# A fused attention, feed-forward and recurrence kernel: other order of work in the two token loops, small loads moved to the front, and the border between attention and the first loop made block-wise

**Profile.** The page is one execution under the profiler, slowest core; times in us unless marked ns, Lnnn a source line. Parts: engine busy times, 40 slices in busy tenths (PEclk is TensorE's granted clock), DMA queues, the critical chain, the costliest instruction groups (busy, mean ns, idle before and its releaser), DMA issues.

```text
span 2698.1 us, 45282 instructions; the slowest of 8 cores (2690.6 to 2698.1 us)
## 1 busy us (share of the span) xinstructions
PE 2272.1 (84%) x14541; PEld 1080.0 (40%) x14541; DVE 1508.2 (56%) x3259; ACT 1760.0 (65%) x2012; POOL 212.6 (8%) x263
## 2 busy tenths in 40 slices
PE   1789999999999999999989657888887778878883
PEld 1442222233233333333323135666565665555551
DVE  3435768566666746666653345555555115656666
ACT  2659788888788888888878556666665114444442
POOL 1240000000000000000000011111111001011010
PEclk9889999999999999999999878989898868888886
DMA  8319000000000020000020433333332703434432
GB/s 190 122 34 141 1 1 1 1 1 1 1 1 1 24 41 8 26 13 20 1 63 3 113 90 93 96 95 95 94 95 64 216 21 87 118 98 114 118 96 77
DMA packets 53835, 166.68 MB, mean 62 GB/s; under 512 B 5223, under 2 KB 5224, under 8 KB 53608
## 3 DMA queue, kind: packets, MB, share of 16 engines
q0 software_dynamic: 24560, 68.60, 14.3%
q1 hardware_dynamic: 29048, 95.18, 10.0%
HBM read 144.28 MB, written 44.04 MB: 70 GB/s over the span
## 4 chain that ended last, share of the span: by engine, by line
PE 59%; DVE 19%; issue 12%; ACT 6%; DMA 2%; DVEq 1%; POOL 0%; ACTq 0%; POOLq 0%; SPq 0%
PE psA L734 10%; PE psB L712 9%; PE psB L745 7%; PE psB L746 7%; PE psB L694 5%; PE psB L1473 4%; DVE BIG L1403 3%; PE psA L426 3%; PE psA L1781 3%; DVE SCR L1236 2%; PE psB L1756 2%; DVE SCR L1407 2%; DMA BIG<-ind 2%; DVE WA L1382 1%; PE psA L1108 1%
## 5 line engine op out<-in xcount | busy, mean ns | idle before, releaser
L778 ACT ACTIVATE BIG<-psA,negC 128x1024 bf16<-128x1024 f32 x1024 | 1124.5, 1118 | 205.1 <-PE psA L734 203.3
L745 PE MATMUL psB<-BIG,WA 128*128 128x512 bf16 x1024 | 392.9, 384 | 24.2 <-DVE SCR L815 23.7
L734 PE MATMUL psA<-BIG,WA 64*128 64x512 bf16 x2048 | 402.1, 389 | 9.1 <-ACT BIG L778 3.4
L746 PE MATMUL psB<-BIG,WA 128*128 128x512 bf16 x1024 | 391.4, 382 | 0.0
L734 PEld LDWEIGHTS psA<-BIG,WA 64*128 64x128 bf16 x2048 | 100.6, 93 | 451.3 <-issue 451.3
L823 DVE RECIPROCAL SCR<-SCR 64x128 f32<-64x128 f32 x256 | 231.9, 929 | 5.3
L1145 ACT ACTIVATE SCB<-SCR 128x1024 bf16<-128x1024 f32 x96 | 101.2, 1054 | 148.0 <-DVE SCR L1236 101.2
L1764 ACT ACTIVATE WA<-psB,isig 128x512 bf16<-128x512 f32 x64 | 43.7, 682 | 233.0 <-PE psB L1756 233.0
L842 DVE CAST BIG<-psB 128x512 bf16<-128x512 f32 x66 | 45.6, 692 | 213.1 <-PE psB L694 213.1
L745 PEld LDWEIGHTS psB<-BIG,WA 128*128 128x128 bf16 x1024 | 100.4, 98 | 160.7 <-issue 71.8
L1473 PE MATMUL psB<-BIG 128*128 128x256 bf16 x1024 | 152.0, 313 | 14.5 <-ACT BIG L1539 14.5
(11 more groups left out here) (264 smaller groups left out, 3116.8 us busy)
## 6 DMA issues: line engine op xcount, KB each, us to landing
SCR<-bet POOLq DMA_DIRECT2D x64, 512.0 KB, 6.7
SCR<-x SPq DMA_DIRECT2D x56, 512.0 KB, 4.2
xres<-SCR SPq DMA_DIRECT2D x32, 512.0 KB, 2.6
SCR<-xres SPq DMA_DIRECT2D x32, 512.0 KB, 4.0
xout<-SCR SPq DMA_DIRECT2D x32, 512.0 KB, 2.8
m_d<-BIG SPq DMA_DIRECT2D x3, 2048.0 KB, 7.7
BIG<-m_d POOLq DMA_DIRECT2D x3, 2048.0 KB, 11.7
BIG<-wq POOLq DMA_DIRECT2D x4, 1024.0 KB, 34.0
```

Of the source, the lines that this page charges most:

```text
L734: ins = t.matmul(psA[:, (n % 2) * 1024 + a * 512:(n % 2) * 1024 + (a + 1) * 512], latT[a * 64:(a + 1) * 64, kt * 128:(kt + 1) * 128], qTp[ ...
L745: t.matmul(psB[:, 0:512], LAv[:, kt, 64:192], p[:, 0:512], start=(kt == 0), stop=(kt == NKT - 1))
L746: t.matmul(psB[:, 512:1024], LAv[:, kt, 0:128], p[:, 512:1024], start=(kt == 0), stop=(kt == NKT - 1)).then_inc(S["at_pv"], 1)
L778: s.activation(PT[:, (n % 4) * 1024:(n % 4 + 1) * 1024], psA[:, (n % 2) * 1024:(n % 2 + 1) * 1024], AF.Exp, bias=negC[:, n // NKT:n // NKT ...
```

**Timings so far.**

| | us |
|---|---|
| median of 3 runs | 2699.72 |
| lowest run | 2698.22 |
| the profiled execution, its own time | 2699.66 |
| its span (slowest core) | 2698.1 |
| PE busy | 2272.1 (84%) |
| ACT busy | 1760.0 (65%) |
| DVE busy | 1508.2 (56%) |
| granted TensorE clock, mean of the core | 0.923 |

**Computes.**

```python
def ref(x):                                    # x: (8, 4096, 1024) float32
    x = x + attention(_ln(x))                  # 8 heads of 256, keys and values from a latent of 64
    x = x + ffn(_ln(x))
    x = x + recurrence(_ln(x))                 # h = h @ A.T + x_t @ B.T ; y = h @ C.T, A, B, C spectrally normalised
    x = x + ffn(_ln(x))
    return x

def ffn(xf):
    gates_c = calibrate(xf @ cluster_sigs.T); ci = argmax(gates_c)       # 8 clusters
    gates_t = calibrate(xf @ sigs.T)                                     # 64 tiles
    li = argmax(gates_t of cluster ci); tile = ci * 8 + li
    comp = tanh(gelu(xf @ compress_w1 + b1) @ compress_w2 + b2)          # 256, then 2 values
    hh = relu(comp @ spline_w1[tile] + spline_b1[tile])
    mag = hh @ spline_w2[tile] + spline_b2[tile]
    y = xf + mag * directions[tile] * output_scale
    return layernorm(y) * gamma + beta
```

**Patch.** It does not add or remove computation; it changes where things stand. In the front, the three small constant loads are issued ahead of the large weight loads on the same queue, the weight product `pe_wqp` is gathered in steps 6 and 7, and the projection of six blocks moves one step later. At the border, `x` is loaded for the first two token groups without waiting for the last normalisation of attention, the output projection waits only for the query blocks it reads, and the last block's normalisation is done on VectorE after the first group's first pieces. In both loops `pe_scores` is split in two (`pe_cw` comes later), `dve_z` and `dve_route1` are split in two, and the order of items within a pass is another one on TensorE, ScalarE and VectorE.

```diff
-        PROJ = {7: 0, 8: 1, 9: 2, 10: 3, 11: 4, 12: 5, 14: 6, 16: 7}
-        WQ_STEP = {4: (0, 1), 5: (2, 3), 6: (4, 5), 7: (6, 7)}
+        PROJ = {8: 0, 9: 1, 10: 2, 11: 3, 12: 4, 13: 5, 14: 6, 16: 7}
+        WQ_STEP = {6: (0, 1, 2, 3), 7: (4, 5, 6, 7)}
...
             g.dma_start(out=idn_b[:], in_=I["idn"]).then_inc(S["id_ld"], 16)
+            pool_setup_loads(g)
             g.dma_start(out=wkn, in_=I["wku"]).then_inc(S["wk_ld"], 16)
...
             g.dma_start(out=WKVB, in_=I["wkvT"]).then_inc(S["kv_ld"], 16)
-            pool_setup_loads(g)
...
-                if n in N_OF:
+                if n in N_OF and N_OF[n][0] < NST - 1:
                     dve_norm(v, *N_OF[n])
...
                 y.dma_start(out=gam_t, in_=I["gam"]).then_inc(S["gb_ld"], 16)
-                y.wait_ge(S["at_ov"], NOV * NST)
...
             for g in range(3):
+                if app == 0 and g == 2:
+
+                    y.wait_ge(S["at_ov"], NOV * NST)
                 load(g)
...
             if q:
                 t.wait_ge(S["m_v"], 8 * q)
-                t.wait_ge(S["ge_a"], 2 * q)
...
             ins.then_inc(S["sc_p"], 1)
+
+        def pe_cw(t, app, g):
+            q = app * NG + g
+            t.wait_ge(S["tr_a"], 2 * q + 2)
+            if q:
+                t.wait_ge(S["ge_a"], 2 * q)
             for mc in range(2):
...
-            if g == 0 and a == 0:
-                t.wait_ge(S["at_ov"], NOV * NST)
+            if g % 2 == 0 and a == 0:
+                t.wait_ge(S["at_ov"], NOV * (2 * g + 4))
...
@@ def pe_tail0(t): @@
                 if ok(k + 1):
                     pe_wo(t, k + 1, 0)
-                if 0 <= k - 2 < NG:
+                if ok(k - 2):
                     pe_p1(t, k - 2, 0)
                     pe_p1(t, k - 2, 1)
+                    pe_p1(t, k - 2, 2)
+                if ok(k):
+                    pe_cw(t, 0, k)
                 if ok(k + 1):
                     pe_wo(t, k + 1, 1)
-                if ok(k):
-                    pe_comp(t, 0, k)
-                if 0 <= k - 2 < NG:
-                    pe_p1(t, k - 2, 2)
+                if ok(k - 1):
+                    pe_tr3(t, k - 1)
+                if ok(k - 2):
                     pe_p1(t, k - 2, 3)
                 if ok(k - 1):
-                    pe_tr3(t, k - 1)
-                if ok(k):
+                    pe_xb(t, k - 1, 0)
+                if ok(k):
+                    pe_comp(t, 0, k)
                     pe_oht(t, 0, k)
+                if ok(k - 1):
+                    pe_xb(t, k - 1, 1)
+                if ok(k):
                     pe_spl(t, 0, k)
                 if ok(k - 1):
-                    pe_xb(t, k - 1, 0)
+                    pe_xb(t, k - 1, 2)
+                if ok(k + 1):
+                    pe_tr2(t, 0, k + 1)
                 if ok(k):
                     pe_dirs(t, 0, k, 0)
                 if ok(k - 1):
-                    pe_xb(t, k - 1, 1)
+                    pe_xb(t, k - 1, 3)
                 if ok(k):
                     pe_dirs(t, 0, k, 1)
-                if ok(k - 1):
-                    pe_xb(t, k - 1, 2)
-                if ok(k + 1):
-                    pe_tr2(t, 0, k + 1)
-                if ok(k - 1):
-                    pe_xb(t, k - 1, 3)
...
@@ def act_tail0(s): @@
                 if ok(k):
                     act_tanh_s(s, 0, k)
-                    act_gelu(s, 0, k)
...
                 if ok(k - 1):
                     act_apply_c(s, k - 1)
-                if ok(k):
-                    act_tanh_c(s, 0, k)
...
+                    act_tr3(s, k - 1)
+                if ok(k):
+                    act_gelu(s, 0, k)
...
                     act_xb(s, k - 1, 0)
+                if ok(k):
+                    act_tanh_c(s, 0, k)
...
                 if ok(k - 1):
                     act_xb(s, k - 1, 3)
+                if ok(k):
+                    act_sq_y(s, 0, k, 0)
+                    act_sq_y(s, 0, k, 1)
...
@@ def dve_tail0(v): @@
             for k in range(-1, NG + 2):
+                if k == 0:
+                    for j in range(10):
+                        dve_norm(v, NST - 1, j)
...
                 if ok(k + 1):
                     dve_x2(v, 0, k + 1, 0)
-                if ok(k):
-                    dve_route1(v, 0, k)
                 if ok(k - 1):
                     dve_lnc(v, k - 1)
-                if ok(k + 1):
-                    dve_x2(v, 0, k + 1, 1)
+                if ok(k):
+                    dve_route0(v, 0, k)
                 if ok(k - 1):
                     dve_nbc(v, k - 1)
                 if ok(k):
-                    dve_cp(v, 0, k)
+                    dve_route1(v, 0, k)
+                if ok(k + 1):
+                    dve_x2(v, 0, k + 1, 1)
...
                 if ok(k):
+                    dve_cp(v, 0, k)
                     dve_oht(v, 0, k)
...
@@ def pe_tail1(t): @@
                 if ok(k + 1):
                     pe_ys(t, k + 1, 1)
                 if ok(k):
-                    pe_comp(t, 1, k)
+                    pe_cw(t, 1, k)
                 if ok(k + 2):
                     pe_step(t, k + 2, 1)
                     pe_step(t, k + 2, 2)
                 if ok(k):
+                    pe_comp(t, 1, k)
                     pe_oht(t, 1, k)
                 if ok(k + 2):
                     pe_step(t, k + 2, 3)
                 if ok(k):
                     pe_spl(t, 1, k)
+                if ok(k + 1):
+                    pe_tr2(t, 1, k + 1)
+                if ok(k):
                     pe_dirs(t, 1, k, 0)
-                if ok(k + 1):
-                    pe_tr2(t, 1, k + 1)
-                if ok(k):
                     pe_dirs(t, 1, k, 1)
...
@@ def act_tail1(s): @@
                 if ok(k):
                     act_tanh_c(s, 1, k)
-                if ok(k + 2):
-                    act_step(s, k + 2, 1)
-                if ok(k + 2):
-                    act_step(s, k + 2, 2)
+                if ok(k + 1):
+                    act_apply_a(s, 1, k + 1)
                 if ok(k + 2):
                     act_step(s, k + 2, 3)
                 if ok(k + 1):
-                    act_apply_a(s, 1, k + 1)
                     act_tr2(s, 1, k + 1)
...
@@ def dve_tail1(v): @@
                 if ok(k - 1):
                     dve_lnb(v, 1, k - 1)
-                    dve_z(v, 1, k - 1, 0)
-                    dve_z(v, 1, k - 1, 1)
+                    dve_z0(v, 1, k - 1, 0)
+                    dve_z1(v, 1, k - 1, 0)
...
                 if ok(k + 1):
                     dve_lna(v, 1, k + 1)
                 if ok(k):
+                    dve_cp(v, 1, k)
+                if ok(k - 1):
+                    dve_z0(v, 1, k - 1, 1)
+                if ok(k):
                     dve_oht(v, 1, k)
                 if ok(k + 1):
                     dve_nba(v, 1, k + 1)
+                if ok(k - 1):
+                    dve_z1(v, 1, k - 1, 1)
```

More of the change, by code:

```diff
@@ L1296, in dve_first, with dve_route0, dve_route1 @@
             v.tensor_tensor(d3, e3, mxs[:, 2:4].unsqueeze(2).to_broadcast([128, 2, 8]), ALU.is_ge).then_inc(rv, 1)
-        def dve_route1(v, app, g):
+        def dve_route0(v, app, g):
             q = app * NG + g
-            n = RT * q
             v.wait_ge(S["th_a"], q + 1)
             if q:
-                v.wait_ge(S["rt_v"], n)
+                v.wait_ge(S["rt_v"], RT * q)
                 v.wait_ge(S["oo_v"], q)
-            dve_calib(v, n, tcc[:], gts[:])
-            dve_first(v, n + 4, gts, ohc)
+            dve_calib(v, RT * q, tcc[:], gts[:])
+        def dve_route1(v, app, g):
+            dve_first(v, RT * (app * NG + g) + 4, gts, ohc)
         def dve_route2(v, app, g):
@@ L1392, in dve_lnb, with dve_z0 @@
             v.tensor_scalar(muB[:], s1B[:], 1.0 / D, None, ALU.mult).then_inc(S["lb_v"], 1)
-        def dve_z(v, app, g, a):
+        def dve_z0(v, app, g, a):
             q = app * NG + g
-            n = 4 * q + 2 * a
             if a == 0:
@@ L1401, in dve_z, with dve_z1 @@
                     v.wait_ge(S["lc_v"], 4 * g)
-            v.wait_ge(S["z_v"], n)
+            v.wait_ge(S["z_v"], 4 * q + 2 * a)
             v.scalar_tensor_tensor(tz, xnt(q, a), muB[:, a:a + 1], gam_t, ALU.subtract, ALU.mult).then_inc(S["z_v"], 1)
-            v.wait_ge(S["z_v"], n + 1)
+        def dve_z1(v, app, g, a):
+            q = app * NG + g
+            v.wait_ge(S["z_v"], 4 * q + 2 * a + 1)
             v.wait_ge(S["lb_g"], q + 1)
@@ L1495, in pe_tail0 @@
                     pe_wo(t, k + 1, 0)
-                if 0 <= k - 2 < NG:
+                if ok(k - 2):
                     pe_p1(t, k - 2, 0)
                     pe_p1(t, k - 2, 1)
+                    pe_p1(t, k - 2, 2)
+                if ok(k):
+                    pe_cw(t, 0, k)
                 if ok(k + 1):
                     pe_wo(t, k + 1, 1)
-                if ok(k):
-                    pe_comp(t, 0, k)
-                if 0 <= k - 2 < NG:
-                    pe_p1(t, k - 2, 2)
-                    pe_p1(t, k - 2, 3)
```

(61 more changed lines are left out.)

**Outcome.** Faster: a run takes 4.3% less time than it did.

The changed kernel takes 2584.83 us (median of 4 runs, 2581.31 the lowest), the one before 2698.97 us beside it; the ratio is 0.957, 95% interval 0.955 to 0.960. That is 114 us less.

A forecast was written before the change was run, and what follows sets the result against it. Outside untouched attention, TensorE is busiest but idles waiting for VectorE and ScalarE; VectorE's chain equally sets the first loop's pass. Gains 60 + 30 + 14 + 8 = 112 us, taken as 102, gave 2598 us, range 2545 to 2645.

The forecast's parts named there:

- the cut of 10 us: Whole kernel: the summed gain of 112 us was taken as 102, since such chains usually close on another wait.
- First loop: First token loop: a pass of about 33 us becomes 28.5 to 30 us, 60 us gained over 16 passes.
- The waits that the sum took out: First loop, TensorE: waits for one-hot, x2 tile and transposed copy, 3.4 of 6 us a pass, covered by the new order.
- Second loop: Second token loop: pass about 28 us, 5 us of it waits; 2 us a pass gained, 30 us in all.
- Border: Between attention and the first x2: 9.4 us load and 8 us normalisation leave the path; 14 us gained net.
- The part that was to "come back": Border: some gain lost again as VectorE normalises later and as the compress weights arrive; no separate size given.
- Front: Kernel start: a constant landing at 54 us held all transposes, but x and large weights share transfers; 8 us gained.
- The stated other side: Both loops: delayed products and early transposes make an equally long new wait; 2700 us or slightly above; slower overall given 0.02.

**Why the gain came, and where the forecast was right and wrong.**

**The main cause** is the new order of work in the two token loops, and in it VectorE's, which takes work that can wait out of the chain that closes each pass. With only the first loop reordered the kernel is 40 us faster, with only the second 37.5 us, with only the border 20.5 us and with only the front 23 us (on cores 0 to 3 of the same runs 36, 34, 17 and 24 us); all together it is 114 us faster (2698.97 to 2584.83 us). Putting back VectorE's order alone in the first loop (routing ahead of the third norm's statistics, the second x2 ahead of its bias; only a small sum behind the compress product kept its new place) lost 36.7 of that loop's 40.7 us over 15 passes. Putting back VectorE's two products ahead of x2 in the second loop, and nothing else, lost 51.7 us where the whole reordering had won 30.7. So without VectorE's moves the new orders of TensorE and ScalarE bring 4 us in the first loop and cost 21 us in the second. The other way round, VectorE's new order with the old ones of TensorE and ScalarE, was not run: the gain needs VectorE's order, but whether that order would bring it alone is not shown.

**The chain in the first loop.** (x2 is a token tile after the residual sum, y the same tile after the feed-forward stage.) The chain of waits of the changed kernel in one pass (start us, us, what; a pass of 30.6 us):

```profile
1729.31 0.79 issue
1730.10 0.20 ACT SCB L1152
...
1731.55 1.29 DVE BIG L1411
...
1733.07 1.31 DVE SCR L1419 x2
1734.47 1.30 DVE BIG L1411
...
1742.39 1.23 ACT WA L1545
...
1743.86 1.01 PE psB L1494 x8
...
1747.74 1.75 PE psB L1485 x16
...
1757.49 0.55 PE psA L1115 x2
```

From the last y tile it goes over ScalarE's square, the second norm and its four products on VectorE (1730.5 to 1737.2 us), the third norm's statistics, ScalarE's apply (to 1743.6 us), and TensorE's transposes, B projection and directions back to y. The same stretch before, from the end of the products over the routing, the third norm's statistics, the second x2 and the bias to the apply:

```profile
1728.03 1.15 DVE SCR L1236 x2
1729.17 0.22 DVE pcs L1272
...
1731.95 0.17 DVE lnC L1222
...
1732.66 0.89 DVE SCR L1236
...
1733.89 0.08 DVE lnC L1604
1734.12 1.25 ACT WA L1531
```

Before, 2.8 us of routing and 1.2 us of x2 stood inside it, and from the end of the products to the start of the apply it took 6.1 us (1728.0 to 1734.1). Now it takes 3.9 us (1737.3 to 1741.2): the routing's first part, 1.2 us, fills the time in which GpSimd computes the norm's power, and the rest comes behind the bias. The Trainium skill, page "Trainium Architecture — The Big Picture", section "Inside one NeuronCore", says that each engine has its own instruction stream and that they meet only through semaphores. The trace agrees: VectorE's second norm, for one, stands still for 1.32 us until ScalarE's square has ended. DVE's busy time is 1508.2 us before and 1507.5 us after: only what stands in front of what has moved.

**The forecast total was right by terms that were not.** The sum was 112 us, cut to 102 because such chains usually close on another wait, and the measured gain is 114. The two loops were forecast at 90 us and gave 70, the border and the front at 22 us and gave 40; that these errors cancel is luck, and no row stood behind the cut of 10 us. The mechanism, idle time of TensorE taken out of lines of waiting, is the one that the runs show. The terms:

- First loop, 60 us forecast, 36 us by the stages and 40 us with that loop alone. The mechanism was the one named, VectorE's chain as well as TensorE. The step that failed is the length of the new pass: 28.5 to 30 us by adding durations, 30.1 measured over 15 passes and 30.7 in the steady ones, and 60 us over 16 passes are 3.75 us a pass where 2.7 were won. The waits that the sum took out, for the one-hot, the x2 tile and the transposed copy, 3.4 us a pass, did go, but new ones came: the transposes of the third norm's output wait for its apply 2.75 us where it was 0.9, and the output projection of the next group waits 1.0 us for the last y. TensorE's waits fell from 6.0 to 4.3 us a pass. In the chain itself there are also hand-offs, such as the 1.32 us in which VectorE idles between the last y and the second norm, waiting for ScalarE's square, in every pass. Which of these the sum of durations left out cannot be read from the forecast, and no run takes them apart.
- Second loop, 30 us forecast, 34.5 measured. Two products of 1.3 us were to leave the chain in front of x2, and with these put back the loop's gain is gone. What the forecast did not have is the clock. Over 15 passes 11.5 of the 30.7 us are shorter busy time of TensorE for the same 2421 matmuls, at a mean granted clock of 0.87 for 0.85. And with the products put back under TensorE's new order, the wait of 2.3 us for x2 cost 1.7 us more, since the 16 matmuls behind it ran at a granted clock of 0.67 (5.30 us for 3.62); that is why the loop became slower than before the change, where that wait was 0.6 to 1.8 us and those matmuls ran at full clock.
- Border, 14 us forecast, 19.0 measured. The first x2 comes 17.3 us earlier relative to attention's end (4.6 us behind the last QK for 22.0), and the second one 1.7 us more, since the matmuls between them ran at a granted clock of 0.52 before (3.58 us for eight) and of 1.00 now (1.89 us for eight). The part that was to "come back", VectorE's late normalisation, costs little: its 8.2 us run from 1513.9 to 1522.2 us, while the scores are ready at 1519.9 us, so the copy of the scores is late by 2.3 us and no more; the border alone shows passes of unchanged length behind it.
- Front, 8 us forecast, 21.4 measured (23 us alone). The step that failed is that the transfers shared by x and the large weights would set the time. They set it only up to 54 us, where the DMA share was 1.00 (205 GB/s). Meanwhile the held transposes kept the slots for x occupied, and no load of x was issued between 30.3 and 58.8 us; in the 42 us from 54 us to the first projection x alone was moved at 152 GB/s and a share of 0.46. After the change that stretch takes 27 us at 225 GB/s. That is 15 us. The remaining 6.4 us lie in the projections, which took 94.2 us before and 87.8 us after, with PE's busy time down from 88.3 to 82.9 us at a granted clock of 0.95 and 1.00:

```profile
96.00:190.20 94.20, 88.26 (x650) 46.12 (x652) 37.31 (x79) 46.03 (x62) 42.16 (x41) 0.95 0.16 51
```
```profile
81.00:168.80 87.80, 82.86 (x635) 43.88 (x632) 35.84 (x76) 45.57 (x62) 42.04 (x41) 1.00 0.14 49
```

How much of those 6.4 us goes to the steps' shift and how much to the earlier arrival of x was not tried.

**The stated other side**, that delayed products and early transposes make a new wait as long as the old one and leave 2700 us, did not happen in the second loop: the wait for the apply ahead of the transposes in the second loop is 1.0 us a pass after and was 1.9 us before (both transposes, 11.0 us in 11 passes for 21.5 us). In the first loop it happened in part: 1.9 us more of waiting for the third norm's apply, for 3.4 us of waits removed. And with the products up front under TensorE's new order, the second loop's 15 passes took 21 us longer than before the change.

**What to carry to other kernels.**

In a software pipeline on several engines, write down the chain that closes one pass, hand-offs between engines included (1.3 us here for one of them), and put on each engine ahead of a chain item only what the chain needs; 4.0 us of routing and x2 in front of chain items cost 2.4 us in each pass here. Change the orders of the engines together: TensorE's new order without VectorE's made a loop slower. A wait in front of matmuls can cost more than its length (here 2.3 us, and 1.7 us more by the lower clock behind it). A small load queued behind large ones, if buffers cannot be freed without it, delays the loads that need those buffers: here the constant took 46.8 us to land, and the front was 15 us longer up to its first projection. And check a forecast term by term, since errors of 20 us can cancel in the sum.

**What the runs showed of the hardware beyond the forecast.**

TensorE's clock fell to its lower level in every steady pass of the changed kernel's second loop, though no single wait there was longer than 1.7 us. In the pass shown it falls behind a wait of 1.67 us (granted clock 0.73 over the directions after it, 0.50 over the scores after those), and is still low when the 16 matmuls of the output product start, which take 5.93 us instead of 3.62 us; in the kernel with the products put back it falls a second time, behind the wait of 2.30 us. The kernel before the change had this too: in its pass from 2341.6 to 2371.3 us the granted clock was 0.50 behind the wait of 1.89 us for the one-hot (2362.1 to 2364.0 us) and again from 2368.8 us on, and there it was the compress product that ran slowly at the pass's start (16 matmuls in 3.36 us, after the change 1.91 us). The Trainium skill, page "TensorE: Matmul & The Clock Gate", section "Part 1: The HAM clock gate (the "warmup" mystery)", says that the clock has two states, 1.2 GHz for an idle and 2.4 GHz for a busy engine, set by how busy it has lately been. The trace agrees: the granted clock is 0.60 in the stretch of those 16 matmuls, a mean of the two levels, and 1.00 in the next. Up to 2.3 us a pass (5.93 less 3.62; the same 16 matmuls take 4.45 to 5.93 us in the steady passes) are still lost to it in the second loop of the changed kernel.
